# Two transformer layers on one core: order of scaling in the feed-forward stages, wider averages, and the input turned inside the first norm's block

### What is the reference?

```python
def _ln(x, g, b):
    m = x.mean(-1, keepdims=True)
    v = ((x - m) ** 2).mean(-1, keepdims=True)
    return (x - m) / jnp.sqrt(v + 1e-05) * g + b
...
# first transformer, each of two layers
xl2 = _ln(x, ln2_g, ln2_b)
hid = xl2 @ w1 + b1
hid = hid * jax.nn.sigmoid(1.702 * hid)
return x + hid @ w2
...
# second transformer, each of two layers
h = shift_token(x)
h = (h - mu) / jnp.sqrt(var + 1e-05) * lg + lb
a, g = jnp.split(h @ w1 + b1, 2, axis=-1)
x = x + (a * jax.nn.gelu(g, approximate=False)) @ w2 + b2
```

### What does the change do?

Four things are changed. In both kinds of feed-forward, VectorE scales chunk 2 after the product of unit 0 and chunk 3 after that of unit 1, where it had scaled chunk 2 ahead of unit 0 and chunk 3 ahead of unit 1. In the first kind the product of the sigmoid's bias with 1.702 is taken by ScalarE instead of VectorE. In every norm the averages are taken against 64 equal columns instead of one, and the root reads every 64th value. The input's transposes and the making of constants go into the first norm's block, with two of the constants made at that block's end.

```diff
-        mean = sb("mean", [P, 1])
+        WIDTH = 64
+        mean = sb("mean", [P, WIDTH])
...
-                                last = pe.matmul(psb[:, 4 + c // 2, t % 8:t % 8 + 1], sq[:, t * P:(t + 1) * P], mean[:], start=True, stop=True)
+                                last = pe.matmul(psb[:, 4 + c // 2, t % 8 * WIDTH:(t % 8 + 1) * WIDTH], sq[:, t * P:(t + 1) * P], mean[:], start=True, stop=True)
...
+                        if entry is not None:
+                            entry.turn(pe)
                         deviate(0)
...
-                            act.activation(rstd[:, 8 * h:8 * h + 8], psb[:, 4 + h, 0:8], ACT.Sqrt, bias=eps[:, 0:1]).then_inc(std_rdy, 1)
+                            act.activation(rstd[:, 8 * h:8 * h + 8], psb[:, 4 + h, 0:8 * WIDTH:WIDTH], ACT.Sqrt, bias=eps[:, 0:1]).then_inc(std_rdy, 1)
...
+                                def turn(pe):
+                                    pe.wait_ge(landed, 32)
+                                    for c in range(NCH):
+                                        for j in range(4):
+                                            last = pe.transpose(psb[:, 4 + c, j * P:(j + 1) * P], xtok[:, 4 * c + j, :], ident[:])
+                                        last.then_inc(turned, 1)
+
+                                def prepare(dve, moved):
+                                    dve.memset(mean[:], 1.0 / P)
...
+                                    dve.wait_ge(landed, 32)
+                                    dve.tensor_scalar(centre[:], ident[:], 1.0 / P, None, ALU.subtract)
+                                    for c in range(NCH):
+                                        dve.wait_ge(turned, c + 1)
+                                        dve.tensor_copy(X[:, cs(c)], bank[4 + c]).then_inc(moved, 1)
+
+                                def complete(dve):
+                                    for i in range(2):
+                                        r = slice(64 * i, 64 * i + 64)
+                                        dve.tensor_scalar(centres[i][r, :], ident[r, :], 1.0 / P, None, ALU.subtract)
+                                    dve.tensor_copy(identb[:], ident[:])
...
                     def activate(act, finish):
+                        act.activation(bhs[:], bh[:], ACT.Copy, scale=1.702).then_inc(sloped, 1)
                         finish(0)
...
                     def combine(dve, scale):
-                        dve.tensor_scalar(bhs[:], bh[:], 1.702, None, ALU.mult).then_inc(sloped, 1)
-
...
-                        scale(2)
                         for u in range(4 * NCH):
-                            if u == 1:
-                                scale(3)
+                            if u in (1, 2):
+                                scale(1 + u)
...
-                        scale(2)
                         for u in range(NU):
                             j = u % NJ
                             m = FFN_BLOCKS[j][1]
-                            if u == 1:
-                                scale(3)
+                            if u in (1, 2):
+                                scale(1 + u)
```

More of the change, by code:

```diff
@@ L94, in cs @@
             return slice(c * CH, (c + 1) * CH)
+        Entry = namedtuple("Entry", "flags draw turn prepare complete made")
         Again = namedtuple("Again", "spread take multiply taken")
@@ L99, in build, with layer_norm @@
         Stage = namedtuple("Stage", "flags fetch side multiply activate combine")
-        def layer_norm(tag, src, dst, gain=None, bias=None, loads=None, shift=False, add=None, shifted=None, then=None, squares=None, twice=None, armed=None):
+        def layer_norm(tag, src, dst, gain=None, bias=None, loads=None, shift=False, add=None, shifted=None, then=None, squares=None, twice=None, armed=None, entry=None):
             g = loaded, moved, centred, squared, held, var_rdy, std_rdy, inv, spread, scaled, normed, spread2, taken, multiplied = sems(
@@ L146, in _ @@
                         def _(sp):
+                            if entry is not None:
+                                entry.draw(sp)
                             then.fetch(sp)
@@ L159, in deviate @@
                         def deviate(c):
-                            if add is not None:
+                            if add is not None or entry is not None:
                                 pe.wait_ge(moved, c + 1)
@@ L212, in _ @@
                     def _(act):
+                        if entry is not None:
+                            act.wait_ge(entry.made, 1)
                         act.activation(warm[:], eps[:, 0:1], ACT.Sqrt)
@@ L221, in root @@
                             if twice is not None:
-                                act.activation(rstd[:, 8 * h:8 * h + 8], psb[:, 4 + h, 0:8], ACT.Sqrt, bias=eps2[:, 0:1], scale=1.0 + EPS)
-                                act.activation(rstd1[:, 8 * h:8 * h + 8], psb[:, 4 + h, 0:8], ACT.Sqrt, bias=eps[:, 0:1]).then_inc(std_rdy, 1)
+                                act.activation(rstd[:, 8 * h:8 * h + 8], psb[:, 4 + h, 0:8 * WIDTH:WIDTH], ACT.Sqrt, bias=eps2[:, 0:1], scale=1.0 + EPS)
+                                act.activation(rstd1[:, 8 * h:8 * h + 8], psb[:, 4 + h, 0:8 * WIDTH:WIDTH], ACT.Sqrt, bias=eps[:, 0:1]).then_inc(std_rdy, 1)
                                 return
-                            act.activation(rstd[:, 8 * h:8 * h + 8], psb[:, 4 + h, 0:8], ACT.Sqrt, bias=eps[:, 0:1]).then_inc(std_rdy, 1)
+                            act.activation(rstd[:, 8 * h:8 * h + 8], psb[:, 4 + h, 0:8 * WIDTH:WIDTH], ACT.Sqrt, bias=eps[:, 0:1]).then_inc(std_rdy, 1)
                         square(0)
@@ L280, in _ @@
                             dve.memset(shifted[P // 2:P, :].rearrange("p (b n) -> p b n", b=NB)[:, :, 0:1], 0.0)
+                        if entry is not None:
+                            entry.prepare(dve, moved)
                         if add is not None:
@@ L295, in _ @@
                             then.combine(dve, scale)
+                            if entry is not None:
+                                entry.complete(dve)
                         else:
@@ L298, in _ @@
                             scale(3)
-                clear((g + then.flags if then is not None else g) + ([armed] if armed is not None else []))
+                clear((g + then.flags if then is not None else g) + ([armed] if armed is not None else []) + (entry.flags if entry is not None else []))
         def project_add(tag, weights, sources, dst):
@@ L992, in build @@
             ARMED = 16 * (len(attention_weights(0)) + 1)
[L993 to L1028, removed]
             for l in range(LAYERS):
@@ L1131, in build, with draw @@
                         if l == 0:
-                            layer_norm("n1", X, XL, g1[:, 0:1], b1n[:, 0:1], then=stage, twice=H, armed=armed)
+                            landed, turned, made = sems("start", "landed turned made")
+                            with ExitStack() as sx:
+                                xtok = sb("xtok", [P, NT, P], stack=sx)
+                                def draw(sp):
+                                    sp.dma_start(ident[:], a["c_ident"]).then_inc(landed, 16)
+                                    sp.dma_start(xtok[:], a["L0_attn_x"].rearrange("b (n p) d -> p (b n) d", p=P)).then_inc(landed, 16)
+                                    assert issue(sp, armed, attention_weights(0) + [(rot[:], a["c_rot"])]) == ARMED
+                                def turn(pe):
[7 more added lines that the diff above has]
+                                    for i in range(2):
+                                        r = slice(64 - 64 * i, 128 - 64 * i)
+                                        dve.memset(centres[i][r, :], 0.0)
+                                    dve.memset(eps2[:], EPS * EPS)
+                                    dve.memset(eps[:], EPS).then_inc(made, 1)
+                                    dve.wait_ge(landed, 32)
[4 more added lines that the diff above has]
+                                def complete(dve):
+                                    for i in range(2):
+                                        r = slice(64 * i, 64 * i + 64)
+                                        dve.tensor_scalar(centres[i][r, :], ident[r, :], 1.0 / P, None, ALU.subtract)
+                                    dve.tensor_copy(identb[:], ident[:])
+                                layer_norm("n1", X, XL, g1[:, 0:1], b1n[:, 0:1], then=stage, twice=H, armed=armed,
+                                           entry=Entry([landed, turned, made], draw, turn, prepare, complete, made))
```

### What does the profiler show before the change?

The page is one execution under the profiler, slowest core; times in us unless marked ns, Lnnn a source line. Parts: engine busy times, 40 slices in busy tenths (PEclk is TensorE's granted clock), DMA queues, the critical chain, the costliest instruction groups (busy, mean ns, idle before and its releaser), DMA issues. The chain is left out here.

```text
span 1245.4 us, 29480 instructions
## 1 busy us (share of the span) xinstructions
PE 1092.3 (88%) x11677; PEld 700.1 (56%) x11677; DVE 851.7 (68%) x1513; ACT 617.3 (50%) x1414; POOL 522.6 (42%) x453
## 2 busy tenths in 40 slices
PE   6799889899798879989787998976998989968898
PEld 4488644688534448744345854533665454444797
DVE  4788546788356877523896833588467589998555
ACT  2666445666334669633567923410564357844100
POOL 0676301667205985311796531023444037744100
PEclk9899999899999989999998999989899999988899
DMA  3200000200002210010220000000000011100001
GB/s 82 79 2 2 7 7 17 79 2 2 1 1 51 59 39 3 3 69 16 61 59 14 4 14 15 12 3 4 4 4 4 14 24 18 22 9 1 14 27 53
DMA packets 52791, 28.08 MB, mean 23 GB/s; under 512 B 35474, under 2 KB 46268, under 8 KB 52284
## 3 DMA queue, kind: packets, MB, share of 16 engines
q1 hardware_dynamic: 52668, 26.36, 8.6%
HBM read 17.17 MB, written 1.05 MB: 15 GB/s over the span
## 5 line engine op out<-in xcount | busy, mean ns | idle before, releaser
L359 POOL TENSOR_TENSOR A_pr<-A_pr,A_rs 128x1024 f32<-128x1024 f32 x64 | 121.2, 1895 | 56.7 <-DVE A_rs L426 56.6
L463 ACT ACTIVATE A_pr<-psb,A_nm 128x1024 f32<-128x1024 f32 x64 | 71.2, 1112 | 49.6 <-DVE A_nm L420 49.3
L416 DVE TENSOR_REDUCE A_mx<-psb 128x1 f32<-128x1024 f32 x64 | 78.1, 1220 | 8.7 <-PE psb L372 5.1
L1254 POOL TENSOR_TENSOR F_raw<-F_raw,F_rc 128x1024 f32<-128x1024 f32 x32 | 75.7, 2366 | 16.8 <-DVE F_raw L1324 16.3
L2068 PE MATMUL psb<-M_wd,M_gates 128*128 128x128 f32 x512 | 69.5, 279 | 0.0
L2004 PE MATMUL psb<-XL,M_wu 128*128 128x512 f32 x128 | 68.3, 616 | 1.2 <-ACT M_ST L2126 1.2
L2288 DVE TENSOR_TENSOR M_gates<-M_hall,psb 128x512 f32<-128x512 f32 x64 | 43.9, 688 | 36.0 <-PE psb L2063 35.9
L1107 POOL TENSOR_TENSOR A_KL<-A_kf,A_KH 128x512 fp32r<-128x512 f32 x16 | 22.0, 1377 | 109.1 <-ACT A_KH L1120 109.1
L1272 PE MATMUL psb<-F_wqkv,F_hst 128*128 128x512 f32 x128 | 62.3, 610 | 6.2 <-ACT F_hst L1335 4.5
L2007 PE MATMUL psb<-XL,M_wg 128*128 128x512 f32 x128 | 67.0, 605 | 0.0
L2068 PEld LDWEIGHTS psb<-M_wd,M_gates 128*128 128x128 f32 x512 | 64.0, 191 | 4.3 <-DVE M_gates L2288 2.5
(11 more groups left out here) (376 smaller groups left out, 2928.0 us busy)
## 6 DMA issues: line engine op xcount, KB each, us to landing
F_VS<-F_V SPq DMA_DIRECT2D x62, 128.0 KB, 2.3
F_raw<-in_c_xpos_dram SPq DMA_DIRECT2D x3, 1024.0 KB, 4.7
F_wqkv<-in_L_ffn_wqkv_dram SPq DMA_DIRECT2D x3, 768.0 KB, 7.0
A_w<-in_L_attn_w_dram SPq DMA_DIRECT2D x4, 256.0 KB, 3.5
M_wu<-in_L_ffn_Wup_dram SPq DMA_DIRECT2D x16, 64.0 KB, 2.1
M_wg<-in_L_ffn_Wgate_dram SPq DMA_DIRECT2D x16, 64.0 KB, 2.2
M_wd<-in_L_ffn_Wdown_dram SPq DMA_DIRECT2D x16, 64.0 KB, 1.8
M_sel<-in_c_select_dram SPq DMA_DIRECT2D x16, 64.0 KB, 1.9
```

The costliest lines, as they stand in the source:

```text
L359: pool.tensor_tensor(p, p, rs[:, u % 2:u % 2 + 1].broadcast_to([P, SEQ]), ALU.mult).then_inc(scaled, 1)
L416: dve.tensor_reduce(mx[:, u % 2:u % 2 + 1], sview(u), AX, ALU.max).then_inc(maxed, 1)
L463: act.activation(pr[:, u % NP, :], sview(u), ACT.Exp, bias=nm[:, u % 2:u % 2 + 1], scale=scale, accum_out=su[:, u % 2:u % 2 + 1]).then_inc ...
L1254: pool.tensor_tensor(rs[:, o, :], rs[:, o, :], rc[:, o, :], ALU.add).then_inc(unit, 1)
```

### How fast was the old version?

| | |
|---|---|
| median of three runs | 1252.86 us (1250.28 to 1259.2) |
| profiled execution | 1247.27 us, span 1245.4 us |
| TensorE busy | 1092.3 us, 88% |
| VectorE busy | 851.7 us, 68% |
| ScalarE busy | 617.3 us, 50% |
| GpSimd busy | 522.6 us, 42% |

### Did it help?

The edit saved 1.6% of the run time.

The changed kernel took 1231.86 us (median of four runs, 1229.04 to 1232.77), against 1251.78 us for the kernel before on the same chip (1250.28 to 1259.2). The ratio is 0.9838, 95% interval 0.9805 to 0.987: 16 to 24 us faster, about 20 us. Every later run is told as a ratio to runs of the kernel before made together with it. That ratio is not the quotient of the two medians, and gains in us follow from it.

The account below looks back on a forecast made before the run. TensorE was taken to set the pace, losing time only at the starts of the four feed-forward stages. 10.5 + 3.5 + 1.2 - 1 = 14 us, from 1252.9 to about 1239 us, range 1231 to 1247.

Parts of the forecast that it names:

- All three terms of the forecast: Whole kernel: 10.5 us from feed-forward waits, 3.5 us from the clock less 1 us for wider averages, 1.2 us from the input.
- The order: Four feed-forward stages: scaling after the first activated values removes second-layer matmul waits, 1.44 us at units 0 and 1; 10.5 us.
- The 1 us left at unit 2: First pair of feed-forward stages: 1 us of wait left at unit 2, so about 5 us gained there.
- the two tail waits that were foreseen: First pair of feed-forward stages: 1.4 us of the 7.2 us wait are tail waits, not counted as gain.
- The slope off the path: Feed-forward: the slope moved to ScalarE is off the path; no gain counted for it.
- The clock: Four stage starts after norms: TensorE works during 64-column averages, so half to two thirds of the clock's falls vanish; 3.5 us.
- 1 us for the wider matmuls: Nine norms: the wider averages may cost 1 us, a guess.
- The input: First norm: turning the input in its block removes the 1.05 us pause before the first deviation and the table load; 1.2 us.

### Why was the prediction right, and where it was wrong?

**The outcome and its main cause.** The change made the kernel 1.62% faster (ratio 0.9838, 0.9805 to 0.987), about 20 us. The forecast was 14 us, with a range of 1231 to 1247 us that just holds the measured 1231.86 us. The main cause is VectorE's order in the four feed-forward stages: with that part alone (the slope on ScalarE with it) the kernel took 0.9908 of the time before (0.9876 to 0.9941), 11.5 us. Second come the averages with 64 columns, 5.9 us alone (0.9929 to 0.9976) and about 4.4 us, not clear of zero, when taken out of the whole. Third is the input turned in the first norm's block, 2.1 us alone (0 to 4). The three alone add up to 19.5 us, the measured gain within its interval. All three terms of the forecast lie below the middle of what was measured: 10.5 us against 11.5, 2.5 us (3.5 less 1) against 5.9, and 1.2 us against 2.1. Only the second of them lies outside its run's interval.

**The order: right mechanism, size too small.** The forecast was that the second-layer matmuls wait twice per stage for products that VectorE holds back behind the scaling of chunks 2 and 3, and that both waits go: 10.5 us. Both went: TensorE's idle time before these matmuls fell from 7.2 to 1.6 us in the first pair of stages and from 5.8 to 0.1 us in the second. With chunk 3 alone left ahead of its product, one wait of 1.44 us per stage stayed, and the gain was 5.9 us (3.5 to 8.3), half. The mis-sized step is that each wait was priced at the 1.44 us its row shows. In a run where waited and unwaited matmuls stand side by side, a waited one starts 1.6 us later and puts 0.1 us on the next: 1.7 us. 0.16 us of the pause lie under the modelled end of the matmuls before, which the row counts as busy. From a stage's first matmul to its third second-layer one, stages with no fall of the clock came out 3.0 us shorter in the first pair (9.99 to 6.98 us) and 3.4 us in the second (13.42 to 10.01 us), so about 13 us in four stages by the traces, within the interval of the run.

**The 1 us left at unit 2: not there.** The forecast kept a new wait of 1 us in the first pair of stages, behind the scaling of chunk 3. The changed kernel shows 1.6 us of idle time in that pair, and 1.4 us are the two tail waits that were foreseen.

**The slope off the path: wrong.** It was true of the old order, where the first sigmoid waited 2.02 us for the slope (the product of the bias with 1.702) but the first activated value waited for the scaling anyway. Once the scaling comes after that value, the slope is what the first sigmoid needs. With the slope put back on VectorE in the changed kernel, the sigmoid waited 0.94 us for it, TensorE's waits in the pair rose from 1.6 to 3.5 us, and each of the two stages took 32.04 us in place of 31.12. The move to ScalarE is part of the order's gain, about 2 us by these rows.

**The clock: right kind, too cautious.** The forecast was that 64 columns take away half to two thirds of four falls of the clock, 3.5 us, less 1 us for the wider matmuls. Six norms run straight into a stage. Over all traces the granted clock fell to the half level of 1.2 GHz at the start of the stage behind them 20 times in 30 with one column (five kernels) and once in 18 with 64 (three kernels); each fall shows as a mean of 0.72 over the 6 us there, where 1.00 stands without. A fall costs 1.3 to 1.65 us: a last feed-forward stage in the new order took 35.36 us with one and 33.91 us without, a first one in the old order 45.66 and 44.02 us, a second one in the new order 33.45 and 32.17 us. So 6 x 20/30 - 6 x 1/18 = 3.7 falls fewer are an estimate of 4.8 to 6.1 us, where 5.9 us were measured. The wider matmuls cost nothing that shows: a chunk's averages took 1.00 us in place of 0.95, and the last norm 10.86 us with either. The forecast's reason, that TensorE works during the averages with 64 columns, does not part the two kernels, as the averages filled 0.95 us of TensorE's time with one column as well. Why the wider ones hold the clock is not shown.

The Trainium skill, TensorE: Matmul & The Clock Gate, Part 1, says that how many of a kernel's first matmuls run at the lower level changes from run to run. The traces agree: in four kernels with the same matmuls up to there, the four records of the first two deviations took 3.53, 3.68, 3.75 and once 1.96 us. Farther on the places differ between kernels with the same norms: the kernel before fell at norms 1, 2, 4 and 5 of the six, the one with the feed-forward part alone at 1, 2, 4 and 6.

**The input: the pause right, a part missed, a reason wrong.** The forecast was 1.2 us, for a pause of 1.05 us and a table load. The pause went. The table load was never on the path: before the change ScalarE had been ready at 14.14 us and waited for the first deviation until 14.77. What the forecast missed is that the first deviations can run slowly behind the pause: their four records fell from 3.53 to 1.96 us in the changed kernel and to 2.25 us with the input's part alone; with the columns alone they stayed at 3.75 us. The first matmul of the next stage came 2.4 to 2.5 us sooner. Part of that is luck of the execution: the kernel with chunk 3 alone left ahead of its product kept the pause, and its deviations took 1.96 us too; that matmul came at 21.76 us there, at 22.99 to 23.86 us in the other three kernels with the pause and at 20.17 to 20.61 us in the four without. So removing the pause gave the forecast's size where the deviations were quick anyway, and some 1 to 2 us more where they were not, three times in four. That the missing pause keeps them quick is likely from these eight traces and not shown.

The Trainium skill, TensorE: Matmul & The Clock Gate, Part 1, has it that "the default state is throttled, and activity releases the throttle". By lengths the traces agree: the kernel's first 16 matmuls of 128x128 took 3.67 us before the change, 0.23 us each, and twelve of the same shape at 791 us took 1.57 us, 0.13 us each. The granted clock, which reads 1.00 in both places, does not show it.

**What stays open.** The order's 11.5 us by time and 13 us by traces are not parted. Why the wider averages hold the clock, and why the one fall at 64 columns came (a first pair of 1.95 us in the second layer's feed-forward), was not tried. What the pause does to the first deviations rests on one trace of each kernel.

### What carries over to other kernels?

On an engine that runs in order, ask of each instruction what it waits for, and put it behind those whose inputs come first: here a product that was ready stood behind a scaling that waited on TensorE's own later work. After such a move look again at what had been hidden, like the slope: it may now be what the path waits for. Where tiny matmuls fill a stretch before a pause, more columns may hold the clock up at next to no cost, but judge it by counting falls over several traces, since any single one is partly luck.

### What did the runs show that was not expected?

- Averages with 64 columns take 1.00 us a chunk where one column takes 0.95, and cut the falls of the clock after them from 20 in 30 to 1 in 18.
- A wait that a row prices at 1.44 us cost 1.7 us from start to start.
- With the same matmuls up to there, the four records of the first two deviations took 3.53 to 3.75 us in three traces and 1.96 us in a fourth.
- A stage of the same instructions took from 196.1 to 203.1 us in eight traces, as its mean granted clock went from 0.97 to 0.93. Two single traces can so differ by 7 us in code that no edit of the order touches, and the two of the first comparison did by 4.0 us.
